# Three ring slots moved to memory that is free earlier, and 18 instead of 22 chunks of the last Wo block tile by tile

### What does this kernel compute?

```python
# x: (4, 2048, 4096); 32 heads of 128, 8 groups of keys and values
q = jnp.dot(x, Wq).reshape(b, t, H, HD).transpose(0, 2, 1, 3)
kv = jnp.dot(x, Wkv).reshape(b, t, G, 2, HD).transpose(2, 3, 0, 1, 4)
...
scores = jnp.where(causal[None, None], -jnp.inf, jnp.einsum('bhqd,bhkd->bhqk', q, k))
weights = jax.nn.softmax(scores * (1.0 / HD ** 0.5), axis=-1)
ctx = jnp.einsum('bhqk,bhkd->bhqd', weights, v).transpose(0, 2, 1, 3).reshape(b, t, d)
x = _layernorm(x + jnp.dot(ctx, Wo) + bo)
...
h = jnp.einsum('bsd,nrd->nbsr', x, lora_A)                  # N = 8, rank 16
lora_out = jnp.einsum('nbsr,nor->bso', h, lora_B * coef)
base = jnp.einsum('bsd,od->bso', x, W) + bias
x = _layernorm(x + base + lora_out)
```

### Which lines change?

The ring keeps its 11 slots and their addresses but takes them in another order. Its first three slots are now one that nothing else uses (225056) and two in the memory of the queries of the even head pairs (212992 and 215040), last read in attention step 59. Those three units wait for the score products of that step (`t_s` at 360), the fourth and all later ones for `t_pv` at 128 as before. In the last block of `Wo` 14 instead of 10 chunks run side by side and 18 instead of 22 tile by tile, so that this part holds 9 units instead of 11. The first LoRA product waits for each of its four units where it first uses it, and no longer for all four ahead of its first matmul.

```diff
-OFF_RING = (65536, 67584, 69632, 71680, 204800, 206848, 208896, 210944, 212992, 215040, 225056)
+OFF_RING = (225056, 212992, 215040, 65536, 67584, 69632, 71680, 204800, 206848, 208896, 210944)
 NR = 11
 NE = 8
...
-SIDE_WO = DC - 2 * NR
+SIDE_WO = DC - 2 * NR + 4
 SIDE_W = DC - 2 * NR - 2
...
-            g.wait_ge(S["t_pv"], 128)
             for u in range(NE, UNITS):
+
+                if u == NE:
+
+                    g.wait_ge(S["t_s"], 6 * 60)
+                if u == NE + 3:
+                    g.wait_ge(S["t_pv"], 128)
                 if u == UNITS - 1:
...
             def lora(hf, s):
                 if s == 0:
-                    if hf == 0:
-                        for u in range(4):
-                            unit_here(LAT0 + u)
                     t.wait_ge(S["v_r"], 8 * (NB - 1) + 7 + hf)
                     t.wait_ge(S["v_t"], 8 * hf + 8)
                     t.wait_ge(S["a_t"], 8 * hf + 8)
                 pair = ((3, 0), (1, 2))[hf][s]
                 for kc in range(DC):
+                    if hf == 0 and s == 0 and kc % 8 == 0:
+                        unit_here(LAT0 + kc // 8)
                     mm = t.matmul(bank[6 + hf][:, s * 256:s * 256 + 256],
```

### Where does the old version spend its time?

One profiled execution on the slowest core, in us unless ns is written; L12 is line 12 of the kernel. 1 busy time (PEld: TensorE's weight loads), 2 busy tenths in 40 slices (PEclk: granted clock), 3 DMA queues, 4 the chain that ended last, 5 costly groups with the idle time before them and its releaser, 6 DMA issues.

```text
span 2338.1 us, 40002 instructions; the slowest of 8 cores (2329.4 to 2338.1 us)
## 1 busy us (share of the span) xinstructions
PE 2254.5 (96%) x15040; PEld 1366.7 (58%) x15040; DVE 959.1 (41%) x2066; ACT 624.8 (27%) x1014; POOL 237.9 (10%) x448
## 2 busy tenths in 40 slices
PE   4999999999999999999999889999999899999997
PEld 3888888865666666666666544444444544444443
DVE  0000000007767767767667733222225523333334
ACT  0000000006666665666666630000002300000003
POOL 1000000000000000100000101111110111111110
PEclk8999999999999999999999999999999999999998
DMA  9999999522232222332222229666663455555568
GB/s 159 166 170 170 168 171 168 94 34 42 38 52 40 37 37 37 46 47 37 37 37 37 37 42 193 118 116 117 117 116 54 67 81 83 79 79 83 84 87 290
DMA packets 78088, 214.49 MB, mean 92 GB/s; under 512 B 8784, under 2 KB 11984, under 8 KB 71376
## 3 DMA queue, kind: packets, MB, share of 16 engines
q0 software_dynamic: 63936, 174.19, 48.8%
q1 hardware_dynamic: 13968, 37.76, 5.2%
HBM read 369.30 MB, written 16.78 MB: 165 GB/s over the span
## 4 chain that ended last, share of the span: by engine, by line
PE 93%; DMA 3%; DVE 1%; issue 1%; ACT 1%; POOL 0%; DVEq 0%; ACTq 0%; POOLq 0%
PE P L387 37%; PE P L350 19%; PE P L332 9%; PE P L335 9%; PE P L460 6%; PE P L481 5%; PE P L500 5%; DMA arena<-xs 2%; PE P L505 1%; DMA arena<-wo 1%; PE P L438 1%; PE P L396 1%; PE P L423 1%; DMA arena<-wt 0%; DVE arena L798 0%
## 5 line engine op out<-in xcount | busy, mean ns | idle before, releaser
L387 PE MATMUL P<-arena 128*128 128x512 bf16 x4096 | 910.1, 381 | 13.6 <-DMA arena<-wo 8.8
L387 PEld LDWEIGHTS P<-arena 128*128 128x128 bf16 x4096 | 400.0, 98 | 494.1 <-issue 24.9
L350 PE MATMUL P<-arena 128*128 128x512 bf16 x2048 | 500.0, 379 | 0.7 <-DVE arena L698 0.7
L618 ACT ACTIVATE arena<-arena 128x256 bf16<-128x256 f32 (+7 forms) x256 | 321.7, 1257 | 236.0 <-PE P L460 132.8
L350 PEld LDWEIGHTS P<-arena 128*128 128x128 bf16 x2048 | 200.3, 98 | 204.6 <-issue 0.9
L805 DVE TENSOR_TENSOR arena<-P,arena 128x512 f32<-128x512 f32 x128 | 88.4, 691 | 525.2 <-PE P L396 275.1
L332 PE MATMUL P<-arena 128*128 128x256 bf16 x1984 | 223.3, 274 | 5.9 <-DMA arena<-xs 5.9
L335 PE MATMUL P<-arena 128*128 128x256 bf16 x1984 | 221.7, 273 | 0.0
L460 PEld LDWEIGHTS P<-arena 128*128 128x128 bf16 x2304 | 157.6, 98 | 106.7 <-issue 34.8
L698 DVE CAST arena<-P 128x256 bf16<-128x256 f32 x64 | 27.2, 425 | 462.9 <-PE P L335 414.5
L332 PEld LDWEIGHTS P<-arena 128*128 128x128 bf16 x1984 | 194.9, 98 | 29.3 <-issue 6.1
(11 more groups left out here) (54 smaller groups left out, 1182.7 us busy)
## 6 DMA issues: line engine op xcount, KB each, us to landing
arena<-xs POOLq DMA_DIRECT2D x31, 2048.0 KB, 47.5
arena<-wq POOLq DMA_DIRECT2D x128, 256.0 KB, 6.0
arena<-wt POOLq DMA_DIRECT2D x128, 256.0 KB, 4.5
arena<-wo POOLq DMA_DIRECT2D x120, 256.0 KB, 3.9
arena<-xo SPq DMA_DIRECT2D x64, 256.0 KB, 8.0
out<-arena SPq DMA_DIRECT2D x16, 1024.0 KB, 8.7
arena<-wkv POOLq DMA_DIRECT2D x4, 1024.0 KB, 22.8
arena<-xs POOLq DMA_DIRECT2D x4, 512.0 KB, 25.7
```

Of the source, the lines that this page charges most:

```text
L350: mm = t.matmul(out, wq[h % 2][:, kc * 128:(kc + 1) * 128], xm[:, 2 * hf:2 * hf + 2, kc, :], start=(kc == 0), stop=(kc == DC - 1))
L387: mm = t.matmul(bank[j], ctx[:, kc, i * 128:(i + 1) * 128], w, start=(kc == 0), stop=last)
L618: sc.activation(dst[:, 0:n], src[:, 0:n], AF.Exp, bias=mx[:, col:col + 1], scale=-1.0, accum_out=ls[:, col:col + 1]).then_inc(S["a_exp"], 1)
```

### How long did it take before?

| | us |
|---|---|
| median of 3 runs | 2340.48 (2340.06 to 2501.58) |
| the profiled execution's own time | 2340.12 |
| its span on the slowest core (core 3) | 2338.1 |
| spans of the 8 cores | 2329.4 to 2338.1 |
| TensorE matmuls busy | 2254.5 (96% of the span) |
| VectorE busy | 959.1 (41%) |
| ScalarE busy | 624.8 (27%) |
| L387 matmuls (products with `Wo` and `W`), 4096 | 910.1 busy, 13.6 idle before them |
| TensorE's share of the chain that ended last | 93% |

### What did the forecast say?

TensorE was taken to bound the kernel almost everywhere, so only its losses at two seams could be won: 2340.5 - 7.2 (start of Wo) - 6 (LoRA product) = 2327.3 us. Predicted 2328 us, range 2322 to 2338.

### What happened to the run time?

New time over old: 0.9957, so close to no change.

The changed kernel takes 2330.44 us (median of 5 runs, 2330.12 us the fastest) against 2340.48 us before. Over the undisturbed runs the ratio is 0.9957, with a 95% interval of 0.9940 to 0.9974, so about 10 us are won. (In some runs of most kernels here the cores of one die run at a lower clock and the time is far longer; those are left out of all ratios.)

A forecast was written before the change was run, and what follows sets the result against it.

The forecast's parts named there:

- Start of the Wo product: First Wo matmuls after attention: three ring units in place early let TensorE go on for 33 matmuls, winning 7.2 us.
- The LoRA product: TensorE's wait for four late units and slow first 32 matmuls: of 7.55 us some 1.5 stay, 6 us won.
- the tile-by-tile stretch: Last Wo block, finished tile by tile: no term in the forecast sum, only a possible slowdown with tiles of 18 chunks.
- the sentence on how to lose: 18-chunk tiles outrun VectorE and ScalarE, TensorE waits about 1.5 us at eight tiles, first-seam transfers collide: about 2345 us.
- The forecast of 13 us: Whole kernel: the saving from 7.2 us at the Wo start and 6 us at the LoRA product.

### Why was the prediction right, and where its terms were off?

**The outcome.** The change saves 10 us (2340.48 to 2330.44 us, forecast 2328, range 2322 to 2338), by taking away waits of TensorE for weights. With only the new slot order and the earlier issue of three units the kernel took 0.9972 of the time before, about 6.6 us less; with only the shorter tile-by-tile part and the separate waits of the LoRA product 0.9982, about 4.2 us less. The intervals of the two ratios overlap, but the stages tell them apart. The main cause of the outcome is the first: three units of Wo that are in memory before attention ends. Cut at the same events on all cores, the stage from the end of attention to the last tile of Wo's first block took 46.97 us before and 40.44 us after on the mean core, 41.27 us with the early units alone and 46.58 us with the rest of the change alone.

**Start of the Wo product: right, 7.2 us forecast, 6.5 measured.** The prediction counted on three early units, worth 33 matmuls or 7.3 us, to bridge the time until the next unit lands. That held: no core waits for a transfer there any more. On core 3, from which the 7.2 us were read, TensorE had lost 7.7 us to two waits and to a granted clock of 0.88 in those 14 us; the clock is 1.00 there now. The mean core had lost less. Some cores now wait up to 1.7 us for VectorE's sums of the first block: there VectorE waits for the residual's transfers about as long as before (on core 2 33.1 us against 34.8).

**The LoRA product: right, 6 us forecast, 5.1 measured.** The prediction named the transfer of the four `lora_A` units as the cause, against the timeline, which blamed a ScalarE copy. That is shown: before the change the product began 0.45 us after the last unit had landed, on every core. The forecast let two units arrive early and the other two land during the first half of the product, and so it went: on four cores the last unit landed 1.7 to 2.8 us after the start. Two lines of the diff have a part in it, and they overlap. With the waits put to each unit's first use and all four units still late, the stage from the last tile's sum to the end of the LoRA products shrank from 27.6 us to 23.8; the early units brought it to 22.5. What the early units would have won alone was not run; by the landing times it is some 3.6 us, an estimate.

**The step that failed: the tile-by-tile stretch stood in the sum at nothing.** The forecast had no term for the stretch in which Wo's last block finishes tile by tile; a slowdown there stood in the sentence on how to lose alone, as waits of 1.5 us at each tile. The runs showed two terms there. One is a win that was overlooked: before the change the mean core lost about 2.9 us waiting for the last Wo units, since the first tile uses 11 units in quick succession (on core 3 a wait of 2.92 us, at a granted clock of 0.83 in the 10 us around it). With four more chunks side by side most of that is gone: the stage up to the first tile grew by 3.4 us although 6.1 us more work is in it. The other is a loss of about 4 us: the stage from the first to the last tile shrank by 2.1 us where 6.1 us of work went out of it. Tiles of 18 chunks ask for a tile every 5.7 us, and VectorE and ScalarE, which work in order, give one every 6.2 us, so TensorE loses 0.5 us a tile and not 1.5. The largest wait, 2.1 us once for VectorE's copy of the first transposes, is the start of the same queue: with half the norm left out on both engines it was 1.0 us, tiles came every 5.70 us and the stretch fell from 42.8 to 38.9 us. So the pace of the norm is the cause; which engine's norm counts for more stays open. The two terms leave a loss of 1.4 us, and that they nearly cancel is luck. It is about what the early LoRA units win: with 22 chunks tile by tile put back, the kernel took 0.9957 of the time before, the same as with 18. So the change of the tile length brings nothing measurable here, with the units that it frees early counted in.

The chain of the first tile also holds a 1.28 us table load of ScalarE for the square root, in both kernels. The Trainium skill, in "ScalarE: Activation LUTs", section "What ACT_TABLE_LOAD costs", gives about 1283 ns for the load and about 1380 ns more for a drain at each switch to a different set of tables. The trace agrees on the load, 1.28 us. It shows no drain: the load starts 0.08 us after the instruction that ScalarE waited for has ended, and the square root starts within 0.02 us of the load's end. ScalarE had been idle for 397 us.

**The size of the whole.** The forecast of 13 us went by core 3, the slowest core of the profiled execution before, and core 3 did win 15.0 us: 7.7 at the start of Wo and 6.4 at the LoRA product, close to the 7.2 and 6 forecast, with the tile-by-tile stretch at nothing on that core. But it had been the slowest because it had lost most at these places together. The mean core won 9.8 us, and another core, with other small waits, was the slowest after: core 2 at 2329.2 us, where core 3 was at 2323.1 us. The time of the program fell by about what the mean core won.

### What carries over to other kernels?

When a ring of weight buffers cannot start until an earlier stage is done, look for slots whose memory comes free a step earlier, or is used by nobody, and put them first in the ring's order: a few are enough if their work covers the time until the next transfer lands. Wait for a buffer where its first byte is used, not for a group ahead of the loop; here that was worth 3.8 us while all four units came late. Before a pipelined stretch is cut finer, add up the in-order chain of the engines that follow TensorE, with its rounds between engines, since it can set the shortest tile, as it did here at 6.2 us; and when a waiting time differs from core to core, size the gain by the mean of the cores and not by the slowest one.

### What did the runs show of the hardware that was not expected?

How long a transfer of one 256 KB unit takes to land differs with what is issued around it: 3.9 us in the median of the Wo units on core 3 before the change, but 9.1 us for the first of the eleven that were issued at once at the end of attention, beside transfers of the residual, from its issue at 1388.3 us until TensorE's wait for it ended at 1397.41 us. The last of the eleven landed 27.7 us after its issue. The four LoRA units, with seven units of W issued right behind them, took 6.1 to 9.5 us.

A stretch of idle time cost more than itself here. Before the change, on core 3, the 32 matmuls behind the 5.2 us wait at the LoRA product took 6.01 us, and the granted clock was 0.64 on the mean of the 6 us from 1840 us on, so mostly at the lower of its two levels, 1.2 GHz; the next 32 took 3.66 us at a clock of 1.00, 2.4 GHz. On the eight cores, with waits of 2.5 to 5.9 us ahead of them, the first 32 took 5.3 to 6.0 us. With no wait for units ahead of them, after the change, they take 3.66 us.
